# Splitting the even positions of a recurrent convolution step into two groups of images

### Which function is being tuned?

```python
def _propagate(x, w, axis, reverse):
    xm = jnp.moveaxis(x, axis, 0)
    if reverse:
        xm = xm[::-1]
    def step(prev, cur):
        new = cur + jax.nn.relu(_conv1d(prev, w))   # 9 taps, padding 4
        return (new, new)
    _, outs = jax.lax.scan(step, xm[0], xm[1:])
    ...
x = _propagate(x, w_down, 2, False)
x = _propagate(x, w_up, 2, True)
x = _propagate(x, w_right, 3, False)
x = _propagate(x, w_left, 3, True)
```

### What does the change do?

The 13 images are taken as a group of seven and a group of six. VectorE makes the sum and the new evens for each group in an instruction of its own: two sums, then two times new evens. A new semaphore tells that the first group's evens are there. TensorE issues the first tap of the next step's evens for the first group after that semaphore, and for the second group after the old one; the other four taps take all images as before. Step 1 and the first step of the third sweep keep the undivided tap.

```diff
+FIRST_IMAGES = 7
+        IMAGE_GROUPS = (slice(0, FIRST_IMAGES), slice(FIRST_IMAGES, OWN))
...
-                vec.tensor_tensor(even_sum[:, :], conv_o[:, 0:HALF * OWN], even_conv[:, :], ALU.add).then_inc(s_es, 1)
-                dve.wait_ge(s_es, step)
+                for images in IMAGE_GROUPS:
+                    vec.tensor_tensor(by_position(even_sum[:, :])[:, :, images],
+                                      by_position(conv_o[:, 0:HALF * OWN])[:, :, images],
+                                      by_position(even_conv[:, :])[:, :, images], ALU.add).then_inc(s_es, 1)
                 if k > 2:
 
                     at_least(dve, *evens_used(k - 2))
-                vec.scalar_tensor_tensor(evens(out_cols[:, at, :, :]) if last else by_position(before[:, k % 2, 0, :]),
-                                         by_position(even_sum[:, :]), 0.0, evens(line(d, at)),
-                                         ALU.max, ALU.add).then_inc(s_even, 1)
+                new_evens = evens(out_cols[:, at, :, :]) if last else by_position(before[:, k % 2, 0, :])
+                for half, images in enumerate(IMAGE_GROUPS):
+                    dve.wait_ge(s_es, 2 * step - 1 + half)
+                    made = vec.scalar_tensor_tensor(new_evens[:, :, images], by_position(even_sum[:, :])[:, :, images], 0.0,
+                                                    evens(line(d, at))[:, :, images], ALU.max, ALU.add)
+                    made.then_inc(s_even if half else s_first, 1)
...
-                else:
+                split = step > 1 and step != 2 * STEPS + 1
+                if split:
+                    pe.wait_ge(s_first, step - 1)
+                elif step > 1:
                     pe.wait_ge(s_even, k)
                 for i in range(TAPS // 2 + 1):
                     tap_at, shift = (i + 1) % (PAIRS + 1), (i + 1) % (PAIRS + 1) - PAIRS // 2
                     lo, hi = max(0, -shift), HALF - max(0, shift)
+                    if split and i == 0:
+                        for half, images in enumerate(IMAGE_GROUPS):
+                            if half == 1:
+                                pe.wait_ge(s_even, k)
+                            strips(by_position(conv_e)[:, lo:hi, images], tap(2 * tap_at),
+                                   line_evens[:, lo + shift:hi + shift, images], half == 0, False)
+                        continue
                     last = strips(by_position(conv_e)[:, lo:hi, :], tap(2 * tap_at), line_evens[:, lo + shift:hi + shift, :],
                                   i == 0, i == PAIRS)
```

More of the change, by code:

```diff
@@ L357, in build @@
         s_even = sem("even_positions_made")
+        s_first = sem("even_positions_of_first_images_made")
         s_odd = sem("odd_positions_made")
```

### Where does the old version spend its time?

How to read it: one execution, slowest core, us unless ns; L and a number is a source line. 1 busy time by engine, 2 the same in 40 slices (tenths; PEclk the granted TensorE clock), 3 DMA queues, 4 the chain that set the end, 5 groups by cost and what they waited for, 6 DMA issues and landing times.

```text
span 424.7 us, 12880 instructions; the slowest of 8 cores (416.1 to 424.7 us)
## 1 busy us (share of the span) xinstructions
PE 390.8 (92%) x5418; PEld 311.1 (73%) x5418; DVE 299.4 (70%) x856; ACT 148.9 (35%) x302; POOL 193.3 (46%) x160
## 2 busy tenths in 40 slices
PE   8956859999999999999999996999899989999997
PEld 4644736777777777777677552898799989998996
DVE  3965644878978968878897646466766666766665
ACT  1850334574576676566465676100000000000000
POOL 8300062885888988959869240012311111113432
PEclk9995797999999999999999999899999999999999
DMA  7799892440440430331100002100000000000112
GB/s 191 210 238 197 228 241 67 125 123 6 124 121 8 125 100 2 101 101 48 55 0 2 3 2 104 66 3 2 3 4 2 3 3 4 3 3 2 43 44 82
DMA packets 16122, 29.64 MB, mean 70 GB/s; under 512 B 2064, under 2 KB 11488, under 8 KB 15936
## 3 DMA queue, kind: packets, MB, share of 16 engines
q1 hardware_dynamic: 15648, 28.71, 24.8%
q10 hardware_dynamic: 416, 0.11, 0.1%
HBM read 18.35 MB, written 10.35 MB: 68 GB/s over the span
## 4 chain that ended last, share of the span: by engine, by line
PE 75%; DVE 10%; DMA 7%; ACT 3%; issue 3%; SPq 1%; ACTq 0%; DVEq 0%
PE ps_t L1065 13%; PE ps_t L962 11%; PE ps_m L1065 11%; PE ps_o L982 11%; PE ps_o L1065 9%; PE ps_m L889 9%; DMA parts_of_k_and_q<-parts 4%; DVE row_max L722 4%; PE ps_o L914 3%; PE ps_o L996 2%; DMA kstack<-parts_of_k_and_q 2%; ACT state L650 1%; DMA cst<-small_dram 1%; ACT probs L606 1%; PE ps_m L962 1%
## 5 line engine op out<-in xcount | busy, mean ns | idle before, releaser
L722 DVE TENSOR_REDUCE row_max<-ps_m 128x1 f32<-128x512 f32 x208 | 122.3, 634 | 49.7 <-PE ps_m L889 49.6
L606 ACT ACTIVATE probs<-ps_t 128x512 f32<-128x512 f32 x177 | 96.7, 596 | 59.9 <-PE ps_t L962 56.6
L474 POOL TENSOR_TENSOR sums<-probs 128x1024 f32<-128x1024 f32 x26 | 61.8, 2376 | 80.9 <-ACT probs L606 80.9
L889 PE MATMUL ps_m<-kstack,qstack 96*128 96x256 f32 x384 | 85.0, 307 | 9.7 <-DMA kstack<-parts_of_k_and_q 8.0
L474 POOL TENSOR_TENSOR sums<-sums,probs 128x1024 f32<-128x1024 f32 x36 | 85.5, 2375 | 9.2 <-ACT probs L606 5.0
L962 PE MATMUL ps_t<-qstack,kstack 98*128 98x256 f32 x354 | 80.1, 309 | 6.4 <-issue 4.9
L962 PEld LDWEIGHTS ps_t<-qstack,kstack 98*128 98x128 f32 x354 | 55.1, 192 | 26.6 <-issue 18.4
L889 PEld LDWEIGHTS ps_m<-kstack,qstack 96*128 96x128 f32 x384 | 63.4, 200 | 14.8 <-issue 9.2
L565 POOL COPY state<-before 128x104 f32<-128x104 f32 x44 | 12.1, 274 | 112.9 <-DVE before L853 112.9
L982 PE MATMUL ps_o<-probs,v 128*32 128x256 f32 x768 | 52.6, 391 | 0.0
L1065 PE MATMUL ps_o<-before,w_pairs 128*64 128x91 f32 x960 | 48.3, 243 | 0.0
(11 more groups left out here) (131 smaller groups left out, 436.8 us busy)
## 6 DMA issues: line engine op xcount, KB each, us to landing
parts_of_k_and_q<-parts SPq DMA_DIRECT2D x33, 256.0 KB, 3.7
kstack<-parts_of_k_and_q SPq DMA_DIRECT2D x20, 256.0 KB, 4.1
qstack<-parts_of_k_and_q SPq DMA_DIRECT2D x13, 256.0 KB, 3.9
kstack<-parts_of_k_and_q SPq DMA_DIRECT2D x20, 128.0 KB, 4.9
x_all<-x_dram SPq DMA_DIRECT2D x4, 512.0 KB, 8.2
w_later<-sweep_dram SPq DMA_DIRECT2D x1, 1728.0 KB, 7.9
qstack<-parts_of_k_and_q SPq DMA_DIRECT2D x13, 128.0 KB, 2.9
out_dram<-out_cols SPq DMA_DIRECT2D x3, 416.0 KB, 2.4
```

Of the source, the lines that this page charges most:

```text
L474: engine.tensor_tensor(sums[:, place, :], first, probs[:, tile % P_RING, :], ALU.add).then_inc(s_add[adder], 1)
L606: nc.scalar.activation(probs[:, n % P_RING, 512 * half:512 * half + 512], score_bank(2 * n + half)[0][:, :], ACT.Exp, scale=SCALE).then_in ...
L722: vec.tensor_reduce(row_max[:, p % 2, w, half:half + 1], ps_m[m % M_RING][:, 0:n * L], AX.X, ALU.max).then_inc(s_mr, 1)
L889: last = mm(ps_m[m % M_RING][:, L * k:L * k + L], qstack[0:PARTS, p % Q_RING, h, 128 * qt:128 * qt + 128], kstack[0:PARTS, PLACE[j], h, :] ...
```

### How fast was the old version?

| | before |
|---|---|
| time, median of 3 runs (lowest to highest) | 428.09 us (427.46 to 429.44) |
| the profiled execution: time, span of its slowest core | 426.53 us, 424.7 us |
| TensorE matmul busy | 390.8 us (92%) |
| VectorE busy | 299.4 us (70%) |
| L1065 products of evens in ps_t, weights of the later sweeps | 44.2 us, 900 of 245 ns |
| L1065 products of odds in ps_m, weights of the later sweeps | 40.4 us, 720 of 253 ns |
| L1065 products of sums in ps_o | 48.3 us, 960 of 243 ns |
| L848 sum for the new evens | 16.0 us, 60 of 267 ns, 35.3 us idle before it |
| L860 subtraction for the new odds | 16.0 us, 60 of 267 ns, 6.6 us idle before it |
| L862 new odds | 18.3 us, 59 of 310 ns |

### What was expected?

The prediction took the loop odds, sums, odds' subtraction, new odds to bound each step, unshortened by the change. Its terms summed to 0 to 0.02 us in each of 58 steps, 0 to 1 us: 428.4 us, range 425.3 to 431.8.

### What happened to the run time?

New time over old: 1.014, so slower.

The changed kernel took 435.51 us (median of 4 runs, 432.57 to 436.02) against 428.75 us before (4 runs): a ratio of 1.014, with a 95% interval of 1.0101 to 1.0179. It is slower by about 6 us by this ratio, by 6.8 us between the medians. The profiled execution has a span of 430.8 us on its slowest core, against 424.7 us before.

What follows compares the result with a forecast made beforehand.

Steps and rivals of the forecast that it cites:

- Earlier evens are worth nothing, since the loop that sets the step runs through the odds: Each sweep step: the loop odds, sums, subtraction, new odds holds neither evens nor their products; time won becomes waiting before odds' products.
- The price of the small VectorE instructions: Sums and new evens on VectorE: each of four small instructions about 0.21 us, not 0.27; next independent one after about 0.12.
- The first evens are ready 0.11 us sooner: New evens on VectorE: the first group ready about 0.11 us sooner, the second group as late as before.
- Four short products add 0.04 us on TensorE, so the evens' products end 0.05 us sooner: Products of evens on TensorE: four added short products cost 0.04 us; they end about 0.05 us sooner, off the limiting path.
- odd_rest starts 0.01 us later, up to 0.05: VectorE's odd_rest, now behind four instructions: starts 0.01 us later, up to 0.05 if small instructions cost more.
- Some 0.07 us are absorbed ahead of the odds' subtraction: Between odd_rest's end and the odds' subtraction: a 0.10 us gap against 0.03 elsewhere, so some 0.07 us of delay are absorbed.

### Why was the prediction wrong?

The prediction added up 0 to 0.02 us for a step and forecast about the time of before (428.4 us); 0.09 us and 435.5 us were measured. Two of its steps failed: it put the delay of odd_rest (the evens' plus the odds' products for the odd positions, which VectorE adds up behind the new evens) at 0.01 us, and it counted on 0.07 us of slack behind it. Its steps one by one:

- *Earlier evens are worth nothing, since the loop that sets the step runs through the odds*: right for these kernels. With the tap whole on TensorE the products of evens started 0.12 us later than with the change, and the step stayed at 2.59 us. With the old order of waits they started 0.10 us sooner than before the change, and the step was still 0.02 us longer than before. But the prediction took the loop to hold nothing of the evens, and that was wrong: on VectorE odd_rest stands behind the sums and the new evens, so new evens that started 0.07 us later, with nothing else changed, made the step 0.07 us longer.
- *The price of the small VectorE instructions* (0.21 us each, the next one after about 0.12): right; they took 0.208 and 0.213 us, and the two sums started 0.13 us apart.
- *The first evens are ready 0.11 us sooner*: wrong; their products started 0.04 us sooner. The reversed waits took 0.07 of it.
- *Four short products add 0.04 us on TensorE, so the evens' products end 0.05 us sooner*: too low, without effect on the time. The records of the evens' products cover 1.06 us in place of 0.98; their ends are modelled. By the prediction's own terms 0.11 less 0.04 leaves 0.07 and not 0.05.
- *odd_rest starts 0.01 us later, up to 0.05*: wrong, 0.09 us. Of this the order of the waits makes 0.07; 0.02 are left (the step of 2.52 us with the old order of waits). The diff showed the reversal; the prediction priced the instructions and not the waits between them.
- *Some 0.07 us are absorbed ahead of the odds' subtraction*: this step turned a delay into no change, and it is false. The subtraction starts 0.36 us after odd_rest starts before the change and 0.37 after it, although the last products of sums start at the same place in the step. The gap of 0.10 us behind odd_rest was read as waiting for the sums' products; it is another late wait issued by itself. With those two waits reversed in the kernel before, the gap fell to 0.03 us, the step to 2.43 us and the time by 1.1% (0.75% to 1.5%). There was no slack, so the delay of odd_rest went into every step in full: 0.09 us x 59 = 5.3 us of the 6 us measured.

The Trainium skill, "Perfetto Trace Analysis", section Identifying Dependency Chains, says that instructions waiting on several engines may have separate semaphore instructions put in front of them. This case's trace agrees: the chain of the kernel with the reversed waits of the new evens shows that instruction as a piece of 0.02 us between the sum and the new evens. The Trainium skill, "VectorE: DVE Perf Modes", section Rules for kernel authors, advises to lower the number of operations and not of semaphores. No run here changed the number of semaphores alone; what the runs add is that with the same operations and the same semaphores the order of two waits moved the time by 0.7% in one place and 1.1% in the other.

What stays open:

- The remaining 0.02 us of a step is put down to two more instructions on VectorE by the time from the first sum to odd_rest (0.51 us with the split and the old order of waits, 0.48 us without the split), but no run took one of the two splits alone.
- No run has the split together with the better order of waits in both places. With the odds' subtraction freed, TensorE went from the evens' products to the odds' without a pause, so there earlier evens might count.
- The first sum of each step has its two waits in the worse order in all six kernels: its wait for the odds' products is the one issued by itself, and it comes late (0.03, 0.02 and 0.04 us before the sum starts, in the chain of the kernel with the reversed waits of the new evens). It stands on the loop that sets the step. No run reversed it, so what it is worth is not shown.

### What carries over to other kernels?

Where an instruction on the critical chain waits for two semaphores, look at which wait the compiled program issues by itself, and make that the one fulfilled early; here the late one had to stand first in the source. A constant gap between two dependent instructions that is larger than elsewhere on the same engine (0.10 us against 0.03) is a cost to explain, not slack to count on. And before splitting work to feed an engine sooner, check that the loop that repeats runs through it: here the step's loop went through the odds, and with the old order of waits put back evens that came 0.10 us sooner gained nothing.

### What was not expected of the hardware?

A wait that VectorE's sequencer handles alone costs about 0.07 us when it is the one that comes late, and nothing that these traces show when it is fulfilled early: 0.10 us from the end of the producer to the start of the consumer against 0.03 us for a wait carried by the instruction, the same for the new evens and for the odds' subtraction. In steps of 2.5 us that is nearly 3%.
